# Loading the expert weights of a mixture-of-experts layer two experts to a DMA

## The chip, the cores and the metric

The kernel runs on one core of one Trainium2 chip. The metric is the device time of one execution in microseconds (us); the time of a kernel is the median of its runs.

## The reference, cut to what matters

One decoder layer on 1024 tokens (4 x 256) of width 256: linear attention with 32 heads, cross-attention with 8 heads, then a mixture of 64 experts. Only the last part meets the change:

```
scores = softmax(x @ gate_weight.T)            # 1024 tokens x 64 experts
topk_w, topk_i = top 6 of the 3 best groups of 8 experts
slot = flat * C + minimum(pos, C - 1)          # C = 96 places per expert
buf  = zeros(E * C, H).at[slot].set(x[tok]).reshape(E, C, H)
g    = einsum('ech,emh->ecm', buf, Wg)         # H = 256, M = 176
u    = einsum('ech,emh->ecm', buf, Wu)
out  = einsum('ecm,ehm->ech', silu(g) * u, Wd)
y    = sum over the 6 of out[slot] * topk_w
x    = x + y + shared expert
```

So each of the 64 experts has its own Wg, Wu (together 352 KB in the kernel's layout) and Wd (176 KB), each used once.

## The kernel before, in words

The kernel is one program with the order of every engine written out by hand; engines meet through counting semaphores. It runs through attention (weights streamed in four groups), cross-attention, the gate and the shared expert, and then the expert loop, over e = 0 to 63.

In the expert loop each engine has its own part of the work of expert e:

- POOL (GpSimd) issues two indirect DMAs per expert. `gather(e)` (L541) brings 96 rows of 256 floats of the normalized tokens from DRAM into `xe`; `scatter(e)` (L547) writes the 96 weighted output rows `oe` to `y_rows` in DRAM. The first 8 gathers come ahead, then POOL alternates: `scatter(e)`, `gather(e + 8)`. A scatter waits for `oe_moved` of its expert, so the gather behind it waits too.
- PE (TensorE) does, per turn e of its loop: `gate_up(e + 2)` (L1353, 2 matmuls written, 4 in the trace), `transpose_tokens(e + 3)` (L1345, needs gather e + 3), `transpose_hidden(e + 1)` (L1361) and `down(e)` (L1369). `gate_up` waits for the semaphore of its weights (L1349), `down` for its own (L1365).
- DVE moves the transposed tokens and multiplies, ACT does the Silu (L738), moves the hidden rows (L743) and scales the output into `oe` (L748).
- SP (SyncE) loads the weights. `wgu_s` and `wd_s` are rings of `RING` = 8 places. `load_expert(e)` (L356 to L360) waits until `gate_up(e - 8)` is done, issues the DMA of Wg and Wu (L358), waits until `down(e - 8)` is done and issues the DMA of Wd (L360). Each place has a semaphore of its own for either ring. SP takes these steps in order: the load of Wg and Wu of expert e + 1 stands behind the wait for `down(e - 8)`.

The first 8 experts' weights are loaded early in attention (L362), between the zeroing of `y_rows` (L353) and the loop that loads the later groups of attention weights (L364). The other 56 are loaded from L400 on, as the expert loop frees the places. At the end SP waits for all scatters, loads `over_s` and the rows of `y_rows`, and DVE sums the six rows of each token (L1074).

SP's DMAs are one queue (q1 in the profile), POOL's indirect DMAs another (q0); both are carried by the same 16 DMA engines.

Of the kernel before, what the change touches and what calls it, by code (L numbers as in the profile page):

```python
# [14 lines left out]
P = 128  # L15
# [7 lines left out]
B, S, D = 4, 256, 256  # L23
T = B * S
TILES = T // P
KT = D // P
# [9 lines left out]
E = 64  # L36
# [4 lines left out]
M = 176  # L41
MH = M // 2
# [3 lines left out]
RING = 8  # L46
# [25 lines left out]
def at_least(eng, sem, value):  # L72

    if not isinstance(value, int) or value > 0:
        eng.wait_ge(sem, value)
# [17 lines left out]
def decoder_layer(nc, x_in, ctx_in, wq_in, wk_in, wv_in, wo_in, bo_in, gate_in, wgu_in, wd_in, sgu_in, sd_in, out):  # L93
    ctx = ExitStack()
    with ctx:
        def sb(name, shape, dt=F32):
            return ctx.enter_context(nc.sbuf_tensor(name, shape, dt))

        def sem(name):
            return ctx.enter_context(nc.semaphore(name))  # L100
# [36 lines left out]
        wgu_s = sb("wgu_s", [P, RING, KT * 2 * M])  # L137
        wd_s = sb("wd_s", [MHP, RING, 2 * D])
# [119 lines left out]
            chosen_ready pairs_ready at_ready tab_made tab_read xeT_made xeT_moved gu_made silu_done he_ready heT_made heT_moved  # L258
            oe_made oe_moved over_made out_ready out_stored over_loaded""".split()
        s = {n: sem(n) for n in names}  # L260
        wgu_loaded = [sem(f"wgu_loaded{i}") for i in range(RING)]
        wd_loaded = [sem(f"wd_loaded{i}") for i in range(RING)]
        gathered = [sem(f"gathered{i}") for i in range(RING)]
        scattered = [sem(f"scattered{i}") for i in range(RING)]
        y_loaded = [sem(f"y_loaded{i}") for i in range(YRING)]
# [45 lines left out]
        def _(sp):  # L311
# [41 lines left out]
                    sp.dma_start(y_rows[(2 * j + i) * rows:(2 * j + i + 1) * rows, :].rearrange("(p k) n -> p (k n)", p=P),  # L353
                                 zeros[:, :]).then_inc(s["y_zeroed"], 16)

            def load_expert(e):  # L356
                at_least(sp, s["gu_made"], e - RING + 1)
                sp.dma_start(wgu_s[:, e % RING, :], wgu_in[e]).then_inc(wgu_loaded[e % RING], 16)  # L358
                at_least(sp, s["oe_made"], e - RING + 1)
                sp.dma_start(wd_s[0:MH, e % RING, :], wd_in[e]).then_inc(wd_loaded[e % RING], 16)  # L360

            for e in range(RING):  # L362
                load_expert(e)
            with sp.Fori(2, GROUPS) as g:  # L364
                load_group(g)

# [30 lines left out]
            sp.wait_ge(s["xn_ready"], 3 * TILES)  # L397
            for j in range(TILES):
                sp.dma_start(h_rows[j * P:(j + 1) * P, :], xn_s[:, j, :]).then_inc(s["h_stored"], 16)
            for e in range(RING, E):  # L400
                load_expert(e)

            for i in range(RING):
                sp.wait_ge(scattered[i], 16 * TURNS)
# [674 lines left out]
        def _(pe):  # L1079
# [266 lines left out]
                ins.then_inc(s["xeT_made"], 1)  # L1346

            def gate_up(e):
                pe.wait_ge(wgu_loaded[e % RING], e // RING * 16 + 16)  # L1349
                pe.wait_ge(s["xeT_moved"], e + 1)  # L1350
                at_least(pe, s["he_ready"], e - 1)
                for k in range(KT):
                    ins = pe.matmul(ps[0:CAP, e % 2, 0:2 * M], xeT[:, e % 2, k, :], wgu_s[:, e % RING, k * 2 * M:(k + 1) * 2 * M],  # L1353
                                    start=(k == 0), stop=(k == KT - 1))
                ins.then_inc(s["gu_made"], 1)
# [6 lines left out]
                ins.then_inc(s["heT_made"], 1)  # L1362

            def down(e):
                pe.wait_ge(wd_loaded[e % RING], e // RING * 16 + 16)  # L1365
                pe.wait_ge(s["heT_moved"], e + 1)
                at_least(pe, s["oe_moved"], e - 1)
                for k in range(2):
                    ins = pe.matmul(ps[0:CAP, 4 + e % 2, 0:D], heT[:, e % 2, k, :], wd_s[:, e % RING, k * D:(k + 1) * D],  # L1369
                                    start=(k == 0), stop=(k == 1))  # L1370
                ins.then_inc(s["oe_made"], 1)
# [18 lines left out]
            for e in range(3):  # L1390
                transpose_tokens(e)
                if e:
                    gate_up(e - 1)
            transpose_hidden(0)
            for e in range(E):
                if e + 2 < E:
                    gate_up(e + 2)
                if e + 3 < E:
                    transpose_tokens(e + 3)
                if e + 1 < E:  # L1400
                    transpose_hidden(e + 1)
                down(e)
# [42 lines left out]
```

## Time and profile before

| | us |
|---|---|
| median of 3 runs | 651.41 |
| lowest and highest of them | 648.62, 651.5 |
| own time of the profiled execution | 649.25 |
| its span | 647.5 |

Share of the span that each engine is busy: PE 83%, DVE 42%, ACT 38%, POOL 40% (without the issuing of DMAs that the page does not count). The profiled execution lies 2.16 us under the median, and its span is 1.75 us shorter than its own time. The expert loop lies between about 444 us (first gather) and 611 us (end of the last scatter's issue); the final sums take the rest, to 647.5 us.

The profile is read by stage: what ends last in the expert loop is what the change can touch, together with the stretch near 49 us in which the first 8 experts are loaded.

### The profile page before, as it was taken

The numbers are of one execution on the slowest core, as the hardware profiler recorded it, in microseconds if no ns is written. First come the engines' busy times: TensorE is split into PE (matmuls) and PEld (weight loads), VectorE is DVE, ScalarE is ACT, GpSimd is POOL, SyncE is SP. The second block draws the span as 40 slices with busy tenths as digits, with TensorE's granted clock in tenths as the row PEclk, the third lists the DMA queues.
The fourth block names the chain that finished last, engine by engine and source line by source line (L and its number), as shares of the span: only waits on it lengthen the run. The fifth ranks groups of instructions, "written<-read, shape, count | busy, mean of one in ns | idle before, by whom it ended". The sixth has DMA issues, their size and how long they took to land.

```text
span 647.5 us, 10006 instructions
## 1 busy us (share of the span) xinstructions
PE 537.9 (83%) x3350; PEld 409.0 (63%) x3350; DVE 270.9 (42%) x626; ACT 245.4 (38%) x569; POOL 258.2 (40%) x243
## 2 busy tenths in 40 slices
PE   2999999999999999626768599876999999999540
PEld 1878878888888888515545466665666566666330
DVE  5233313331333043668787468811222222222188
ACT  2532443243334323068786323200444444444300
POOL 2730221021102100047886014464677777777300
PEclk9999999999999999956685679977999999999955
DMA  8289321002000000074410100001899999998293
GB/s 266 91 327 317 103 70 33 29 30 68 0 0 0 0 0 1 15 223 105 115 49 0 46 20 1 1 0 47 246 291 290 280 258 296 279 288 282 78 331 120
DMA packets 43576, 80.86 MB, mean 125 GB/s; under 512 B 5899, under 2 KB 19445, under 8 KB 43541
## 3 DMA queue, kind: packets, MB, share of 16 engines
q1 hardware_dynamic: 37397, 68.34, 33.9%
q0 software_dynamic: 6144, 12.08, 6.5%
q8 instruction: 19, 0.31, 0.2%
q14 instruction: 16, 0.13, 0.1%
HBM read 65.18 MB, written 15.73 MB: 125 GB/s over the span
## 4 chain that ended last, share of the span: by engine, by line
PE 63%; DVE 12%; DMA 10%; issue 6%; ACT 4%; POOL 3%; SPq 2%; DVEq 0%; POOLq 0%; ACTq 0%
PE ps L1102 25%; PE ps L1353 8%; DMA xe<-h_rows,src_row 7%; PE ps L1369 6%; PE ps L1148 5%; DVE ysum L1074 3%; PE ps L1135 3%; PE ps L1245 2%; PE ps L1296 2%; PE ps L1257 2%; DVE aT_lo L842 2%; PE ps L1380 2%; PE ps L1157 2%; PE ps L1345 2%; PE ps L1311 2%
## 5 line engine op out<-in xcount | busy, mean ns | idle before, releaser
L435 POOL TENSOR_TENSOR w_lo<-w_raw,w_hi 128x1024 fp32r<-128x1024 f32 x16 | 38.1, 2391 | 172.4 <-ACT w_hi L580 172.4
L1353 PE MATMUL ps<-wgu_s,xeT 128*96 128x352 f32 x256 | 87.9, 466 | 0.0
L541 POOL DMA_INDIRECT xe<-h_rows,src_row x64 | 62.5, 976 | 32.1 <-issue 13.4
L1047 DVE COPY xeT<-ps 128x192 f32<-128x192 f32 x64 | 22.9, 358 | 121.3 <-PE ps L1345 121.3
L547 POOL DMA_INDIRECT y_rows<-oe,dst_row x64 | 60.3, 942 | 25.0 <-ACT oe L748 14.9
L1369 PE MATMUL ps<-wd_s,heT 96*96 96x256 f32 x256 | 65.7, 380 | 0.0
L1353 PEld LDWEIGHTS ps<-wgu_s,xeT 128*96 128x96 f32 x256 | 42.2, 166 | 24.2 <-issue 1.1
L1102 PE MATMUL ps<-w_hi,xT_hi 128*128 128x512 f32 x128 | 53.6, 419 | 0.0
L1102 PE MATMUL ps<-w_hi,xT_lo 128*128 128x512 f32 x128 | 50.3, 393 | 0.0
L1102 PE MATMUL ps<-w_lo,xT_hi 128*128 128x512 f32 x128 | 50.0, 391 | 0.0
L1245 PE MATMUL ps<-ident,p_s 128*128 128x128 f32 x128 | 27.2, 351 | 25.6 <-DVE pT_s L908 16.1
L485 POOL TENSOR_TENSOR p_s<-p_s,prs 128x512 f32<-128x512 f32 x32 | 38.7, 1209 | 18.8 <-DVE prs L902 18.8
L608 ACT ACTIVATE k_s<-ps 128x512 f32<-128x512 f32 x32 | 19.1, 598 | 70.8 <-PE ps L1102 70.8
L477 POOL TENSOR_TENSOR k_st<-k_raw,k_st 32x512 fp32r<-32x512 f32 x16 | 21.0, 1315 | 58.1 <-ACT k_st L644 58.1
L748 ACT ACTIVATE oe<-ps,w_slot 96x256 f32<-96x256 f32 x64 | 30.1, 470 | 34.9 <-PE ps L1369 34.9
L842 DVE TENSOR_TENSOR aT_lo<-ps,aT_hi 128x512 fp32r<-128x512 f32 x32 | 22.1, 692 | 45.7 <-ACT aT_hi L592 45.7
L1369 PEld LDWEIGHTS ps<-wd_s,heT 96*96 96x96 f32 x256 | 36.7, 163 | 6.9 <-issue 0.2
L738 ACT ACTIVATE he_a<-ps 96x176 f32<-96x176 f32 x64 | 20.0, 313 | 53.8 <-PE ps L1353 53.8
L1245 PEld LDWEIGHTS ps<-ident,p_s 128*128 128x128 f32 x128 | 18.5, 179 | 31.8 <-POOL p_s L485 17.2
L1102 PE MATMUL ps<-w_hi,aT_hi 128*128 128x256 f32 x128 | 38.5, 301 | 0.0
L603 ACT ACTIVATE qT<-ps 128x512 f32<-128x512 f32 x32 | 19.2, 599 | 47.1 <-PE ps L1102 47.1
L819 DVE COPY kv_s<-ps 64x260 f32<-64x260 f32 x32 | 13.6, 426 | 55.5 <-PE ps L1135 55.3
(165 smaller groups left out, 1181.6 us busy)
## 6 DMA issues: line engine op xcount, KB each, us to landing
wgu_s<-in_wgu SPq DMA_DIRECT2D x64, 352.0 KB, 11.8
wd_s<-in_wd SPq DMA_DIRECT2D x64, 176.0 KB
y_rows<-zeros SPq DMA_DIRECT2D x16, 384.0 KB, 6.1
y_t<-y_rows SPq DMA_DIRECT2D x8, 768.0 KB, 5.2
k_raw<-in_ctx SPq DMA_DIRECT2D x24, 128.0 KB, 2.6
q_raw<-q_rows SPq DMA_DIRECT2D x24, 128.0 KB, 2.9
w_raw<-in_wq SPq DMA_DIRECT2D x4, 512.0 KB, 6.4
w_raw<-in_wk SPq DMA_DIRECT2D x4, 512.0 KB, 3.8
```

Of the source, the lines that this page charges most:

```text
L435: pool.tensor_tensor(w_lo[:, part, :], w_raw[:, part, :], w_hi[:, part, :].bitcast(F32), ALU.subtract).then_inc(s["w_lo_ready"], 1)
L485: pool.tensor_tensor(p_s[:, i, :, :], p_s[:, i, :, :], inverse, ALU.mult).then_inc(s["p_normed"], 1)
L541: pool.indirect_dma_start(xe[:, e % RING, :], None, h_rows, bass.IndirectOffsetOnAxis(ap=src_row[:, e:e + 1], axis=0), bounds_check=row_bo ...
L547: pool.indirect_dma_start(y_rows, bass.IndirectOffsetOnAxis(ap=dst_row[:, e:e + 1], axis=0), oe[:, e % RING, :], None, bounds_check=y_boun ...
L748: nc.scalar.mul(oe[:, e % RING, :], ps[0:CAP, 4 + e % 2, 0:D], w_slot[:, e:e + 1]).then_inc(s["oe_moved"], 1)
L842: nc.vector.tensor_tensor(aT_lo[:, :, cols], ps[:, AT, :].rearrange("p (a n) -> p a n", a=PAIRS), aT_hi[:, :, cols].bitcast(F32), ALU.subt ...
L1047: nc.vector.tensor_copy(xeT[:, e % 2, :, :].rearrange("p k n -> p (k n)"), ps[:, 2, 0:KT * CAP]).then_inc(s["xeT_moved"], 1)
L1102: ins = pe.matmul(bank, lhsT, rhs, start=(n == 0), stop=(n == 3 * len(pairs) - 1))
L1148: ins = pe.matmul(ps[:, HO + p // 2, (p % 2) * w:(p % 2 + 1) * w], qT[:, p, (b * TB + t) * P:(b * TB + t + 1) * P], kv_s[:, p, :, :].rearr ...
L1245: ins = pe.transpose(ps[:, PT, q * P:(q + 1) * P], p_s[:, h % PRING, m, k * P:(k + 1) * P], ident[:, :])
L1353: ins = pe.matmul(ps[0:CAP, e % 2, 0:2 * M], xeT[:, e % 2, k, :], wgu_s[:, e % RING, k * 2 * M:(k + 1) * 2 * M], start=(k == 0), stop=(k = ...
L1369: ins = pe.matmul(ps[0:CAP, 4 + e % 2, 0:D], heT[:, e % 2, k, :], wd_s[:, e % RING, k * D:(k + 1) * D], start=(k == 0), stop=(k == 1))
```

## The change

The weights of experts 2p and 2p + 1 lie side by side in DRAM, for each partition (`wgu` goes from 64 x 128 x 704 floats to 32 x 128 x 2 x 704). One DMA fills two neighbouring places of the ring: 704 KB for Wg and Wu, 352 KB for Wd. A DMA is issued when both places are free, that is when the second of the two experts that held them is done. Two places share one semaphore.

```
-        wgu_loaded = [sem(f"wgu_loaded{i}") for i in range(RING)]
-        wd_loaded = [sem(f"wd_loaded{i}") for i in range(RING)]
+        wgu_loaded = [sem(f"wgu_loaded{i}") for i in range(RING // 2)]
+        wd_loaded = [sem(f"wd_loaded{i}") for i in range(RING // 2)]
...
-            def load_expert(e):
-                at_least(sp, s["gu_made"], e - RING + 1)
-                sp.dma_start(wgu_s[:, e % RING, :], wgu_in[e]).then_inc(wgu_loaded[e % RING], 16)
-                at_least(sp, s["oe_made"], e - RING + 1)
-                sp.dma_start(wd_s[0:MH, e % RING, :], wd_in[e]).then_inc(wd_loaded[e % RING], 16)
-
-            for e in range(RING):
-                load_expert(e)
+            def load_experts(pair):
+
+                e, i = 2 * pair, 2 * pair % RING
+                at_least(sp, s["gu_made"], e + 1 - RING + 1)
+                sp.dma_start(wgu_s[:, i:i + 2, :], wgu_in[pair]).then_inc(wgu_loaded[i // 2], 16)
+                at_least(sp, s["oe_made"], e + 1 - RING + 1)
+                sp.dma_start(wd_s[0:MH, i:i + 2, :], wd_in[pair]).then_inc(wd_loaded[i // 2], 16)
+
+            for pair in range(RING // 2):
+                load_experts(pair)
...
-            for e in range(RING, E):
-                load_expert(e)
+            for pair in range(RING // 2, E // 2):
+                load_experts(pair)
...
-                pe.wait_ge(wgu_loaded[e % RING], e // RING * 16 + 16)
+                pe.wait_ge(wgu_loaded[e % RING // 2], e // RING * 16 + 16)
...
-                pe.wait_ge(wd_loaded[e % RING], e // RING * 16 + 16)
+                pe.wait_ge(wd_loaded[e % RING // 2], e // RING * 16 + 16)
...
-        "wgu": gu.reshape(E, 2 * M, KT, P).transpose(0, 3, 2, 1).reshape(E, P, KT * 2 * M),
+        "wgu": gu.reshape(E // 2, 2, 2 * M, KT, P).transpose(0, 4, 1, 3, 2).reshape(E // 2, P, 2, KT * 2 * M),
```

`wd` is laid out anew in the same way: E // 2 x 88 partitions x 2 x 512 floats. Per partition one expert's Wg and Wu are 704 floats (2816 bytes) and its Wd 512 floats (2048 bytes); side by side they are 5632 and 4096 bytes.

## Rows read from the trace of the kernel before

**Rows 1.** The page's chain of waits: shares of the span by line.
```profile
PE ps L1102 25%; PE ps L1353 8%; DMA xe<-h_rows,src_row 7%; PE ps L1369 6%; PE ps L1148 5%; DVE ysum L1074 3%; PE ps L1135 3%; PE ps L1245 2%; PE ps L1296 2%; PE ps L1257 2%; DVE aT_lo L842 2%; PE ps L1380 2%; PE ps L1157 2%; PE ps L1345 2%; PE ps L1311 2%
```

**Rows 2.** Waits of the expert loop, 445 to 612 us: total, times, longest.
```profile
PE ps L1345 <- DMA xe<-h_rows,src_row: 7.0, 7, 4.7
PEld ps L1353 <- issue: 1.1, 4, 0.3
```

**Rows 3.** POOL's two lines: duration min/median/max ns, first and last start, landing.
```profile
L541 POOL DMA_INDIRECT xe<-h_rows,src_row x56: 968/973/979, 457.5 to 596.5; - x56
...
DMA to landing us min/median/max: 5.4/6.7/7.5
...
L547 POOL DMA_INDIRECT y_rows<-oe,dst_row x64: 918/942/962, 456.2 to 609.9; - x64
```

**Rows 4.** Timeline of the loop's end: start us, us, engine, line [idle before].
```profile
586.38 0.97 POOL L541 DMA_INDIRECT xe<-h_rows,src_row  x1 [0.30 <-PE ps L1345]
...
587.42 0.33 SPq L358 DMA_DIRECT2D wgu_s<-in_wgu  x1
...
593.47 0.38 PE L1345 MATMUL ps<-ident,xe 96*128 96x96 f32 x2 [0.48 <-DMA xe<-h_rows,src_row]
...
594.92 0.47 ACT L748 ACTIVATE oe<-ps,w_slot 96x256 f32<-96x256 f32 x1 [0.55 <-PE ps L1369]
...
596.49 0.97 POOL L541 DMA_INDIRECT xe<-h_rows,src_row  x1 [0.30 <-PE ps L1345]
...
597.30 0.47 ACT L748 ACTIVATE oe<-ps,w_slot 96x256 f32<-96x256 f32 x1 [0.55 <-PE ps L1369]
597.77 0.95 POOL L547 DMA_INDIRECT y_rows<-oe,dst_row  x1 [0.31 <-ACT oe L748]
...
601.87 1.35 PE L1353 MATMUL ps<-wgu_s,xeT 128*96 128x352 f32 x4
...
603.05 0.33 PE L1345 MATMUL ps<-ident,xe 96*128 96x96 f32 x2
...
609.86 0.92 POOL L547 DMA_INDIRECT y_rows<-oe,dst_row  x1 [0.30 <-issue]
```

**Rows 5.** Busy time of the engines from 456 to 597.5 us, granted clock, DMA.
```profile
456.00:597.50 141.50, 139.50 (x685) 89.95 (x684) 34.27 (x114) 62.36 (x171) 107.35 (x112) 1.00 0.96 282
```

**Rows 6.** Tile wgu_s: all its loads, then those of two stretches with landing.
```profile
L358 SPq DMA_DIRECT2D wgu_s<-in_wgu x64: 328/331/1061, 49.2 to 589.8; - x64
...
L358 SPq DMA_DIRECT2D wgu_s<-in_wgu x3: 335/339/353, 451.0 to 458.2; - x3
DMA to landing us min/median/max: 3.1/3.6/4.0
...
L358 SPq DMA_DIRECT2D wgu_s<-in_wgu x4: 330/330/331, 562.1 to 569.8; - x4
DMA to landing us min/median/max: 13.5/13.7/13.8
```

**Rows 7.** SP's own waits over the span: total, times, longest.
```profile
SPq L360 <- PE ps L1369: 99.8, 56, 4.1
```

**Rows 8.** DMA queues from 445 to 610 us: packets, MB, share of 16 engines.
```profile
q1 hardware_dynamic: 13608, 30.28, 61.3%
q0 software_dynamic: 6048, 11.88, 25.3%
```

**Rows 9.** DMA queues from 64 to 72 us, then from 614.5 to 617.5 us.
```profile
q1 hardware_dynamic: 830, 1.73, 71.5%
...
q1 hardware_dynamic: 220, 0.92, 86.1%
```

**Rows 10.** Tile xe, 445 to 460 us: gathers before the weight loads begin.
```profile
L541 POOL DMA_INDIRECT xe<-h_rows,src_row x9: 963/965/1212, 443.9 to 457.5; - x9
DMA to landing us min/median/max: 2.7/2.9/4.0
```

More of the change, by code:

```diff
@@ L1432 @@
         "gate": by_rows(L0_ffn_gate_weight),
-        "wgu": gu.reshape(E, 2 * M, KT, P).transpose(0, 3, 2, 1).reshape(E, P, KT * 2 * M),
-        "wd": np.asarray(L0_ffn_Wd).transpose(0, 2, 1).reshape(E, 2, MH, D).transpose(0, 2, 1, 3).reshape(E, MH, 2 * D),
+        "wgu": gu.reshape(E // 2, 2, 2 * M, KT, P).transpose(0, 4, 1, 3, 2).reshape(E // 2, P, 2, KT * 2 * M),
+        "wd": np.asarray(L0_ffn_Wd).transpose(0, 2, 1).reshape(E, 2, MH, D).transpose(0, 2, 1, 3).reshape(E // 2, 2, MH, 2 * D).transpose(0, 2, 1, 3),
         "sgu": np.concatenate([by_rows(L0_ffn_Sg), by_rows(L0_ffn_Su)], axis=2),
```

## The prediction

> **What bounds the kernel now.** The chain of waits over the whole span comes first: the expert loop stands in it with PE's lines 1353 and 1369 and with the gathers' DMA; the weight loads do not stand in it at all [rows 1]. The rest of the span (attention, cross-attention, the shared expert, the final sums) has no load that the change touches, so only the loop is costed, apart from the first 8 experts' loads.
>
> The loop's waits come next. PE waits for a gather 7 times, 7.0 us in all, and what stands ahead of L1353 is 1.1 us of issue, so no weight load was late [rows 2]. Who makes the gathers late? The view of POOL's lines says: its first scatter starts at 456.2 us and its last gather at 596.5 us [rows 3]. Between them lie 56 scatters of 0.942 us and 55 gathers of 0.973 us with 0.30 us ahead of each [rows 3, 4], so 56 x 1.242 + 55 x 1.273 = 139.6 us, in a stretch of 140.3 us. POOL has less than 1 us of slack there: it issues one scatter and one gather each 2.52 us without a rest. PE without a stall needs 2.38 us for an expert (the outputs of two experts at 594.92 and 597.30 us [rows 4]). **So the loop runs at POOL's pace of issue,** and PE, 139.5 us busy of 141.5 [rows 5], spends what it has in hand on waiting for POOL. The granted clock is 1.00 there (2.4 GHz), with no step to gain.
>
> The third thing near its limit is the DMA: 0.96 of the 16 engines' time, 282 GB/s [rows 5]. A load of Wg and Wu lands after 3.6 us at the loop's start and after 13.7 us at 562 to 570 us [rows 6]: in some 44 experts the weights fall 10.1 us behind their issue, and the ring's depth swallows that. Gathers land after 2.9 us ahead of the weight loads [rows 10] and after 6.7 us beside them [rows 3].
>
> **The change part by part.**
>
> SP's issues. 64 of the 128 weight issues go, of some 0.33 us each [rows 6]. SP waited 99.8 us for L1369 at L360 [rows 7]; it has time for them. Nothing waits for SP's issue as such: 0 us. The first four pairs are still issued from 49 us on [rows 6], some 400 us before their first use, and what follows them on SP's queue is moved by a few tenths: 0 us.
>
> When a load is issued. SP takes its waits in order. Before, the output of expert e - 8 released Wd of e and, right behind it, Wg and Wu of e + 1. After, the output of e - 7 releases Wd of e and e + 1, then Wg and Wu of e + 2 and e + 3. So Wd of an even expert goes one expert (2.52 us) later, Wd of an odd one and Wg and Wu of an even one at the same time, Wg and Wu of an odd one 2.52 us earlier. The one with least in hand is Wg and Wu of the even expert: issued at the same time, but complete only when the odd one's 352 KB are in as well. These are two thirds of an expert's weights, so at the loop's pace 0.67 x 2.52 = 1.7 us more. The lead: expert 62's load was issued at 587.42 us and its matmuls began at 601.87 us [rows 4], 14.4 us. The worst landing was 13.7 us [rows 6], so 15.4 us with nothing gained on the DMA: 1.0 us late, for a few experts near 565 us. What hides it: the output of expert 56 is done at 594.92 + 0.47 us and POOL's scatter of it starts at 597.77 us [rows 4], 2.4 us later. A PE that comes 1.0 us later still finds POOL late. Cost 0; if that cover is gone, 1 us for each pair until the backlog shrinks, some 3 us. Wd of an even expert has 7 experts of lead, over 16 us, and is ahead of the late load in the queue: 0.
>
> The DMA engines' time. Bytes stay; in q1 there are 13608 packets for 56 experts [rows 8], 243 each: 128 + 88 rows, and 27 more that carry no weights. Two experts as one would make 6804. What a packet of twice the size saves no row shows at these sizes, so two rows bound it. The weights alone cost 71.5% x 16 x 8 us / 1.73 MB = 52.9 us of an engine per MB, the rows of 6144 bytes that the final sums load 86.1% x 16 x 3 / 0.92 = 44.9 [rows 9]. For the 0.54 MB of an expert that is 28.6 or 24.3 us of one engine, over 16 engines 1.79 or 1.52: 0 to 0.27 us per expert, 0 to 15 us over 56. I take the middle, some 7 us of DMA time, as the packets come near the larger size. **None of it is loop time by itself,** as the DMA does not end last; it shrinks the 10.1 us of backlog.
>
> The Trainium skill (DMA: Bandwidth & Descriptors, Why small descriptors are slow) puts the overhead of a packet at about 3 cycles beside one per 32 bytes; as an estimate that is 91 cycles for 2816 bytes and 179 for 5632, so 1.6% saved, near the lower bound of the rows. By it the backlog would stay near 9 us, and the loop's time would be the same, since POOL still sets it.
>
> The gathers. They share the engines with the packets that double. Their wait beside the weights is 6.7 - 2.9 = 3.8 us [rows 3, 10]. Below: with less backlog it falls to the 5.4 us of the fastest landing [rows 3]. Above: it doubles with the packets, 10.5 us. What can be borne: from a gather's landing to the output of that turn 1.45 us (593.47 to 594.92), 0.47 us for ACT, 0.2 for the semaphore, 0.95 and 0.31 us for the scatter, together 3.4 us [rows 4], and gather e + 8 follows output e, which is five turns ahead of the turn that needs it. POOL gives 5 x 2.52 = 12.6 us, so a landing of up to 9.2 us costs nothing. I take 6.5 us, nearest to now: the backlog that makes gathers wait becomes shorter, the single packet longer.
>
> The tail. The last gather is issued at 596.49 us by POOL's pace and its tokens are transposed at 603.05 us [rows 4], 6.6 us later. Behind it PE has two more experts and POOL its last scatters. With 5.4 us in its place PE ends 1.1 us sooner. POOL bounds it: after the gather 8 scatters follow, 7 x 1.24 us from 597.77 us, so the last one starts at 606.5 us at the earliest and not at 609.86 us [rows 4]: 3.4 us is the most that the whole change can give.
>
> Sum: 0 + 0 + 0 - 1.0 us in the tail. The profiled execution took 649.25 us (span 647.5 and 1.75 around it), which would be 648.3 us; the median shown is 2.16 us above it, and I forecast the median: 651.41 - 1.0, **about 650.4 us**. A measurement here tells a change of some 0.5%, 3.3 us, from none, so this is no change.
>
> **The rivals.**
>
> *Gathers behind long packets (slower).* At 10.5 us of landing a turn takes (3.4 + 10.5) / 5 = 2.78 us, 0.26 us more than POOL's 2.52; times 56 is 14.6 us. It decides from a landing of 9.2 us on. But a slower turn also lets the DMA catch up, and then the gathers wait less, so the loop would settle where the DMA has no backlog: the 10.1 us that the ring swallowed become loop time, less what the DMA saves. Price 3 to 10 us, I take 6: 657 us. For it: gathers already went from 2.9 to 6.7 us by such packets. Against: they stopped near 7 us while the weights' landing went on to 13.7 us, so they do not wait for the whole backlog. The Trainium skill (DMA: Bandwidth & Descriptors, Queues, rings and completion order) says that a DMA engine goes round its queues and changes only after a whole packet, which speaks for this rival: a gather's share would stand behind twice the bytes. The rise from 2.9 to 6.7 us agrees with sharing of that kind, but no row shows what doubles.
>
> *The DMA was the brake (faster).* If the 15 us of DMA time come and gathers land in 2.9 us, PE's stalls go. For it: the DMA's 0.96. Against: POOL's issue without rest, which leaves 3.4 us: 648.0 us, just beyond what can be told.
>
> *Weights late.* If the packets save nothing and POOL's 2.4 us of cover are used up by later gathers, the 1.0 us per pair shows: some 3 us, 654 us.
>
> *The two places are not one packet.* If each partition's run is still cut per expert, q1 keeps 56 x 216 packets with weights; then only order and completion differ: 651.4 us.
>
> **How the numbers follow.** Forecast 0.60, gathers behind long packets 0.20, DMA the brake 0.08, weights late 0.07, no longer packets 0.05. Faster by over 0.5%: 0.07 of the brake and 0.03 of the forecast's own scatter, 0.10. Slower by over 0.5%: 0.18 of the long packets, 0.03 of late weights, 0.01 of the forecast: 0.22. Within 0.5%: 0.68. Most of the chance lies with no change; the forecast's own range is 648.5 to 653. The range reaches down by the runs' scatter (2 to 3 us, 648.62 to 651.5) below the brake's 648.0, to 646.5, and up past the slower rival's middle, to 658.5; the rival's far end and the rest, some 0.14, are left out.
>
> **What would show it.** Right: POOL's first scatter and last gather still about 140 us apart; q1 with about 6804 packets and 30.28 MB in the loop; gathers landing in 6 to 7 us; PE's wait for gathers near 7 us; loads of Wg and Wu landing below 14.4 us. Long packets: gathers landing at 9 us or more, POOL's idle time ahead of L547 put down to ACT in full microseconds, the distance of first scatter and last gather over 143 us. The brake: gathers near 3 us and the last scatter at 606 to 607 us. Late weights: a wait of L1353 or L1369 for a DMA of wgu_s or wd_s, at even experts alone. The forecast is wrong if that distance changes by over 3 us, or if time moves outside the loop.

## The result and the profile after

| | before | changed |
|---|---|---|
| median of 20 runs, us | 651.49 | 653.66 |
| lowest to highest, us | 648.55 to 655.27 | 648.99 to 663.21 |
| profiled execution's span, us | 647.5 | 651.0 |

The ratio is 1.0041, with a 95% interval of 1.0022 to 1.006: slower, by less than the 0.5% of the prediction, but clear of no change, and on the other side of the forecast's -1.0 us. A ratio here leaves out executions over 1.5% above the fastest of their kernel, so a kernel that itself scatters that far (e1, e11, e14) can have a lower ratio than its medians give.

In the changed kernel the lines from the loads on have numbers higher by 2: the gathers are L543, the scatters L549, the loads of Wg and Wu L360, their matmuls L1355. POOL's two lines with durations and landing, which answer to [rows 3]:

```profile
L543 POOL DMA_INDIRECT xe<-h_rows,src_row x57: 964/976/986, 455.1 to 598.7; - x57
...
DMA to landing us min/median/max: 4.4/6.7/8.1
```

```profile
L549 POOL DMA_INDIRECT y_rows<-oe,dst_row x64: 920/945/965, 458.3 to 613.3; - x64
```

First scatter to last gather is 598.7 - 458.3 = 140.4 us, where it was 140.3: POOL's pace is as before, and gathers land after 6.7 us as before. The stretch's engines and the queues of the loop, which answer to [rows 5, 8]:

```profile
458.30:598.70 140.40, 137.92 (x674) 88.32 (x672) 33.68 (x112) 61.72 (x169) 106.64 (x111) 1.00 0.94 283
```

```profile
q1 hardware_dynamic: 6804, 30.28, 59.6%
q0 software_dynamic: 6110, 12.04, 23.4%
```

q1 has the 6804 packets that two experts in one packet make, half of the 13608 of [rows 8]. Their time did not fall: 59.6% x 16 x 170 us / 30.28 MB = 53.5 us of an engine per MB (the view covers 445 to 615 us), before 61.3% x 16 x 165 / 30.28 = 53.4. The further profiles of the two kernels, e15 and e16, give 54.0 (60.1% of 170 us) and 54.4 (62.4% of 165 us) in the same way. The loop's waits and the late loads' landing, which answer to [rows 2, 6]:

```profile
PE ps L1347 <- DMA xe<-h_rows,src_row: 8.3, 9, 4.7
...
PEld ps L1355 <- issue: 0.9, 3, 0.3
```

```profile
L360 SPq DMA_DIRECT2D wgu_s<-in_wgu x6: 327/328/334, 564.7 to 590.1; - x6
DMA to landing us min/median/max: 9.5/10.9/11.4
```

In this execution no weights are late and the landing is even shorter than the 13.7 us of [rows 6]. What differs lies elsewhere: 2.1 us ahead of the first scatter (458.3 against 456.2) and 1.2 us behind the last gather (14.6 against 13.4 us to the last scatter). One profile of each kernel would have blamed those two places; the experiments do not bear that out.

### The profile page after: what moved, and what is told of

Its sections match the earlier page's. It is cut to its first block, busy times and chain, and to the rows that moved or that the text cites. A ratio compares the mean times of both kernels' runs of the same rounds, so it can differ in the third digit from the quotient of the medians.

```text
span 651.0 us, 9942 instructions
## 1 busy us (share of the span) xinstructions
PE 538.5 (83%) x3350; PEld 410.9 (63%) x3350; DVE 271.3 (42%) x626; ACT 245.3 (38%) x569; POOL 258.8 (40%) x243
## 4 chain that ended last, share of the span: by engine, by line
PE 62%; DVE 12%; DMA 10%; issue 6%; POOL 3%; ACT 3%; SPq 2%; DVEq 0%; POOLq 0%; ACTq 0%
PE ps L1104 25%; PE ps L1355 8%; DMA xe<-h_rows,src_row 7%; PE ps L1371 6%; PE ps L1150 5%; DVE ysum L1076 3%; PE ps L1137 3%; PE ps L1247 2%; PE ps L1298 2%; DVE aT_lo L844 2%; PE ps L1259 2%; PE ps L1159 2%; PE ps L1382 2%; DVE mx L917 2%; PE ps L1347 2%
## 5 line engine op out<-in xcount | busy, mean ns | idle before, releaser
L1355 PE MATMUL ps<-wgu_s,xeT 128*96 128x352 f32 x256 | 87.8, 465 | 0.0
L543 POOL DMA_INDIRECT xe<-h_rows,src_row x64 | 62.6, 978 | 31.8 <-issue 13.4
L549 POOL DMA_INDIRECT y_rows<-oe,dst_row x64 | 60.4, 944 | 26.1 <-ACT oe L750 13.6
L1355 PEld LDWEIGHTS ps<-wgu_s,xeT 128*96 128x96 f32 x256 | 42.1, 166 | 24.1 <-issue 0.9
L1347 PEld LDWEIGHTS ps<-ident,xe 96*128 96x128 f32 x128 | 16.1, 145 | 33.8 <-DMA xe<-h_rows,src_row 20.4
```

Of the source, the lines that this page charges most:

```text
L543: pool.indirect_dma_start(xe[:, e % RING, :], None, h_rows, bass.IndirectOffsetOnAxis(ap=src_row[:, e:e + 1], axis=0), bounds_check=row_bo ...
L549: pool.indirect_dma_start(y_rows, bass.IndirectOffsetOnAxis(ap=dst_row[:, e:e + 1], axis=0), oe[:, e % RING, :], None, bounds_check=y_boun ...
L1347: ins = pe.transpose(ps[:, 2, k * CAP:(k + 1) * CAP], xe[:, e % RING, k * P:(k + 1) * P], ident[0:CAP, 0:CAP])
```

## The experiments

Each was timed in several executions against the kernel before, on the same chip, and profiled once; e15 and e16 are one execution each. The table has the parts of the profiled loops. With the gathers ahead (e11, e12, e18) the stretch from first scatter to last gather holds 53 of each in place of 56, which at POOL's pace is 53 x 1.242 + 52 x 1.273 = 132.0 us; there it does not stand for a quicker POOL.

| | ratio, 95% interval | first gather, us | first scatter to last gather | last gather to last scatter |
|---|---|---|---|---|
| before, first profile | | 443.9 | 140.3 | 13.4 |
| changed, first profile | 1.0041 [1.0022, 1.006] | 445.9 | 140.4 | 14.6 |
| e1 changed again | 1.0005 [0.9976, 1.0034] | 446.7 | 140.1 | 14.4 |
| e2 pairs in the loop alone | 1.0067 [1.0033, 1.0101] | 446.9 | 143.0 | 16.1 |
| e3 pairs for the first 8 alone | 1.0014 [0.9999, 1.0029] | 446.1 | 140.2 | 13.5 |
| e4 layout alone | 0.9999 [0.9971, 1.0026] | 443.8 | 140.2 | 14.0 |
| e5 released by pairs, short packets | 1.0047 [1.002, 1.0073] | 446.9 | 140.4 | 13.5 |
| e6 loads of Wg and Wu first | 1.005 [1.0017, 1.0083] | 444.7 | 140.3 | 14.4 |
| e7 pairs, 10 places | 1.0001 [0.9978, 1.0025] | 444.1 | 140.1 | 15.7 |
| e8 no loads in the loop | 0.9915 [0.9892, 0.9939] | 445.7 | 140.3 | 9.9 |
| e9 as e5, own semaphores | 1.0041 [1.0019, 1.0062] | 445.7 | 141.1 | 16.4 |
| e10 single loads, 7 places | 1.004 [1.0017, 1.0062] | 446.8 | 140.3 | 13.2 |
| e11 gathers ahead | 0.9964 [0.9937, 0.9991] | 447.6 | 132.7 | 16.8 |
| e12 pairs, 10 places, gathers ahead | 0.999 [0.9961, 1.0019] | 446.7 | 132.5 | 16.3 |
| e13 single loads, 6 places | 1.0054 [1.0019, 1.009] | 443.4 | 144.3 | 16.1 |
| e14 pairs, 6 places | 1.0127 [1.0035, 1.022] | 446.7 | 150.6 | 16.6 |
| e15 changed, third profile | | 444.8 | 143.6 | 15.6 |
| e16 before, second profile | | 443.4 | 140.1 | 16.6 |
| e17 single loads, 10 places | 0.9985 [0.9963, 1.0006] | 443.6 | 140.1 | 13.7 |
| e18 e17, gathers ahead | 0.9915 [0.9881, 0.9949] | 443.7 | 132.7 | 13.5 |

**Which part of the change.** e1 is the change as it is. e2 and e3 do one part each, out of the paired layout, e4 neither:

```
e2:  first 8:  sp.dma_start(wgu_s[:, e % RING, :], wgu_in[e // 2][:, e % 2, :])   loop: load_experts(pair)
e3:  first 8:  load_experts(pair)   loop: the single load
e4:  the single load in both
```

> The changed kernel as it is, for a second profile by stage. In the first one the first scatter started 2.1 us later than before (458.3 against 456.2 us), first scatter to last gather was as before (140.4 against 140.3 us) and last gather to last scatter 1.2 us longer (14.6 against 13.4 us). Theory A, the loss is made in the loop's tail: 1.0 us or more there again, and nothing steady ahead of the loop. Theory B, the loss is made ahead of the loop, by the first 8 experts' loads of long packets: 1.5 us or more ahead of the first scatter again. Ratio about 1.004 under both.

> Pairs in the expert loop alone; the first 8 experts are loaded one by one, out of the paired layout. Theory A (tail of the loop): ratio 1.003 to 1.005, last gather to last scatter 1.0 us or more over the kernel before. Theory B (first loads): ratio 0.999 to 1.001, first scatter at 456 to 457 us.

> Pairs for the first 8 experts alone; the loop loads one expert at a time, out of the paired layout. Theory A: ratio 0.999 to 1.001, the loop's parts as in the kernel before. Theory B: ratio 1.003 to 1.005, first scatter 1.5 us or more late.

> The paired layout in DRAM with every load of one expert, as in the kernel before: packets of 2816 and 2048 bytes, now from rows that lie 5632 and 4096 bytes apart. Theories A and B both: ratio 0.999 to 1.001. A third, that the place of the rows in DRAM costs: ratio 1.002 or more, and the loads land later than the 13.7 us of before at their worst.

The pairs in the loop cost (e2). Those of the first loads (e3) and the layout (e4) show no cost, but their intervals reach 1.0029 and 1.0026, so a small one is not excluded. Theory B, that the loss is made by the first loads, falls: e2 loads these one by one and loses all the same. The 2 us ahead of the loop look like scatter: the first gather started at 443.4 to 447.6 us in these profiles, at 446.8 and 447.6 in e10 and e11, which have no pairs, and at 444.8 in e15, which is the changed kernel. Theory A does not hold as put either: e16, the kernel before, took 16.6 us from last gather to last scatter, e3 13.5. e1 by itself tells nothing, since its interval holds both 1.0 and the lower part of that of the first measurement (its medians, 652.32 against 650.39 us, make 1.0030). e2's profile showed something else, a wait that stands in no other profile up to there, total, times and longest, on PE and on its weight load:

```profile
PEld ps L1361 <- DMA wgu_s<-in_wgu: 9.0, 9, 2.0
...
PE ps L1361 <- DMA wgu_s<-in_wgu: 5.0, 7, 1.6
```

That is the rival "weights late" (theory C below). The other candidate was the rival of gathers behind long packets (theory D).

**Packets, order or lead.** e5 keeps the release by pairs and undoes the long packets; e6 moves the load of the next pair's Wg and Wu ahead of the wait for Wd's place; e7 has 10 places in the weights' rings; e8 leaves out the loads of the loop, so that every expert computes with weights of the first eight.

```
e5:  for k in range(2): sp.dma_start(wgu_s[:, i + k, :], wgu_in[pair][:, k, :]).then_inc(wgu_loaded[i // 2], 16)
e6:  load_gate_up(pair + 1); load_down(pair)
e7:  WRING = 10 for wgu_s, wd_s, their semaphores and waits
e8:  no load_experts(pair) behind the first four
```

> Loads are released by pairs as in the change, but each pair is two DMAs of one expert, so the packets are 2816 and 2048 bytes again. Theory C, late weights: a pair is complete 1.7 us later and uses up what the loads of Wg and Wu had in hand whenever the DMA is slow; ratio 1.002 to 1.007 and single runs above 656 us, as with long packets. Theory D, gathers behind long packets: ratio 0.999 to 1.001, gathers landing at no more than 7.5 us.

> Pairs with long packets; SP issues the load of Wg and Wu of the next pair ahead of the wait for Wd's place, so it goes out about 1 us sooner and has 352 KB less ahead of it. Theory C: no wait of PE for wgu_s, few runs above 655 us, ratio 0.999 to 1.002. Theory D: nothing changes, ratio 1.003 to 1.006 with gathers landing at 8 us or more near the end.

> Pairs with long packets and 10 places in the rings of the weights instead of 8: each load has two experts (5 us) more of lead. Theory C: ratio 0.998 to 1.001, no wait for weights, no runs above 655 us. Theory D: the DMA has as much to carry and as long packets, so ratio 1.003 to 1.006. First scatter to last gather stays at 140 us under both, as POOL sets that.

> The 56 loads of Wg, Wu and Wd in the loop are left out, and every expert uses the weights of one of the first 8: the work and the time of all else stay. If POOL's issue sets the loop's pace, first scatter to last gather stays at 139 to 141 us though gathers land near 3 us, and the whole is at most 3.4 us faster (ratio 0.994 to 1.000). If the DMA is the brake, the loop falls to PE's 2.38 us an expert: 8 us or more faster, ratio 0.988 or less.

Short packets cost the same, 1.0047, and the gathers landed within 7.0 us there: the cost does not need the long packets, and theory D falls. e5 has a small handicap of its own, one more issue ahead of an even expert's Wg and Wu: from the issue of expert 10's load to its matmuls it is 13.3 us in e5 and 13.7 us in the changed kernel.

With two places more the cost is not seen, 1.0001 with packets as long as in the changed kernel: that is what theory C expects and D does not. e7 alone is weak evidence, as the changed kernel itself read 1.0005 in e1. Nor did all come as C expected: its profile has one wait of PE for wgu_s, 0.5 us at expert 62, and one run took 655.37 us. Two more places also load two more experts ahead of the loop and leave 54 in it in place of 56; these runs do not part that from the longer lead.

e6 missed what C expected: 1.005 in place of 0.999 to 1.002. Its profile shows no wait for wgu_s, but 0.5 us of PE's weight loads for wd_s, whose loads it puts back; whether that makes its cost was not settled.

e8 tests the prediction's first step. The gathers' and scatters' lines:

```profile
L541 POOL DMA_INDIRECT xe<-h_rows,src_row x64: 963/975/1212, 445.7 to 598.4; - x64
...
DMA to landing us min/median/max: 2.6/2.7/3.8
```

```profile
L547 POOL DMA_INDIRECT y_rows<-oe,dst_row x64: 918/945/965, 458.1 to 608.3; - x64
```

With the DMA relieved, gathers land after 2.7 us, and yet first scatter to last gather is 598.4 - 458.1 = 140.3 us, to a tenth what it was: POOL's issue sets that stretch. The tail falls from 13.4 to 9.9 us, by 3.5, where 3.4 was worked out as the most. The ratio, 0.9915, is 5.5 us and so more than that bound, and below the 0.994 expected. The profiled execution of before lay 2.24 us under the median of its 20 runs, so others probably carry a loss that it does not show; e16 shows one such.

**How often, and how it looks.** e15 and e16 are further profiles of the two kernels.

> The changed kernel, a third profile. If the time ahead of the loop belongs to the change, the first gather starts at 445.9 us or later again; if it is scatter, it may lie anywhere from 443.8 to 447.6 us, where those of the other kernels lay. Last gather to last scatter 14 us or more if the tail's 1 us belongs to the change.

> The kernel before, a second profile. If the time ahead of the loop belongs to the change, the first gather starts at 444 us again; if scatter, anywhere from 443.8 to 447.6. Last gather to last scatter 13.2 to 13.8 us if the tail's 1 us belongs to the change.

The changed kernel, in an execution of 655.37 us: the waits for weights, the loads' landing, and PE's matmuls on wgu_s with the idle time ahead of them.

```profile
PEld ps L1355 <- DMA wgu_s<-in_wgu: 9.6, 11, 1.8
PE ps L1347 <- DMA xe<-h_rows,src_row: 6.7, 7, 4.7
...
PE ps L1355 <- DMA wgu_s<-in_wgu: 4.7, 7, 1.4
```

```profile
L360 SPq DMA_DIRECT2D wgu_s<-in_wgu x6: 327/330/339, 560.2 to 587.1; - x6
DMA to landing us min/median/max: 15.8/16.3/17.0
```

```profile
581.70 1.42 PE L1355 MATMUL ps<-wgu_s,xeT 128*96 128x352 f32 x4 [0.51 <-DMA wgu_s<-in_wgu]
...
584.16 1.35 PE L1355 MATMUL ps<-wgu_s,xeT 128*96 128x352 f32 x4
...
588.10 1.42 PE L1355 MATMUL ps<-wgu_s,xeT 128*96 128x352 f32 x4 [1.39 <-DMA wgu_s<-in_wgu]
...
590.55 1.35 PE L1355 MATMUL ps<-wgu_s,xeT 128*96 128x352 f32 x4
...
593.49 1.42 PE L1355 MATMUL ps<-wgu_s,xeT 128*96 128x352 f32 x4 [0.39 <-DMA wgu_s<-in_wgu]
...
595.95 1.35 PE L1355 MATMUL ps<-wgu_s,xeT 128*96 128x352 f32 x4
```

The kernel before, in an execution of 651.86 us, the same three views:

```profile
PEld ps L1353 <- DMA wgu_s<-in_wgu: 7.2, 13, 1.1
...
PE ps L1353 <- DMA wgu_s<-in_wgu: 1.9, 6, 0.7
```

```profile
L358 SPq DMA_DIRECT2D wgu_s<-in_wgu x11: 330/331/969, 561.7 to 588.2; - x11
DMA to landing us min/median/max: 15.3/15.8/16.3
```

```profile
569.17 1.42 PE L1353 MATMUL ps<-wgu_s,xeT 128*96 128x352 f32 x4 [0.27 <-DMA wgu_s<-in_wgu]
...
572.06 1.42 PE L1353 MATMUL ps<-wgu_s,xeT 128*96 128x352 f32 x4 [0.27 <-DMA wgu_s<-in_wgu]
...
574.99 1.42 PE L1353 MATMUL ps<-wgu_s,xeT 128*96 128x352 f32 x4 [0.30 <-DMA wgu_s<-in_wgu]
```

In both kernels a load that lands after 15 to 17 us is later than its lead of 14.4 us. In the kernel before, PE then waits 0.2 to 0.7 us, and its weight loads wait at each expert from 49 to 61; in the changed one PE waits 0.4 to 1.4 us at even experts, the first of each pair, and never at the other. In e15 the wait reaches POOL: first scatter to last gather is 143.6 us, and a scatter of POOL now waits for the output (ACT) of a turn in which weights were late:

```profile
563.70 0.94 POOL L549 DMA_INDIRECT y_rows<-oe,dst_row  x1 [0.66 <-ACT oe L750]
...
569.37 0.94 POOL L549 DMA_INDIRECT y_rows<-oe,dst_row  x1 [0.93 <-ACT oe L750]
```

In e16 that stretch stays at 140.1 us and the loss lies behind it: 16.6 us from last gather to last scatter, against 13.4.

**Is it the lead?** e9 gives each place its own semaphore under e5's release; e10, e13 and e17 are the kernel before with 7, 6 and 10 places; e14 is the changed kernel with 6.

```
e9:   ...then_inc(wgu_loaded[i + k], 16)   and   pe.wait_ge(wgu_loaded[e % RING], e // RING * 16 + 16)
e10:  WRING = 7     e13, e14:  WRING = 6     e17:  WRING = 10
```

> Loads released by pairs as two DMAs of one expert each (as e5), but each place has its own semaphore, so the even expert waits for its own 352 KB alone. Theory C1, that what costs is that a pair is complete only with its second half: ratio 0.999 to 1.002, no run above 656 us. Theory C2, that what costs is the release by pairs (loads in lumps, Wd of the even expert 2.5 us later): ratio 1.003 to 1.006 as in e5.

> The kernel before with 7 places in the weights' rings instead of 8: every load has one expert (2.5 us) less of lead, packets and semaphores as before. If lateness of the weights is what costs (theory C), a shorter lead costs without any pairing: ratio 1.004 to 1.012, PE waiting for wgu_s in a profile or single runs above 656 us. If it takes pairs (long packets, lumps): ratio 0.999 to 1.001.

> The kernel before with 6 places in the weights' rings: two experts (5 us) less of lead, 9.4 us in place of 14.4. Lead is the cause: loads that land in 10 to 13 us are late, PE waits for wgu_s in the profile, ratio 1.010 to 1.025, well over the 1.004 of seven places. Lead is not the cause: 1.004 or less, no waits for wgu_s.

> The changed kernel with 6 places. Lead is the cause: pairing costs more the shorter the lead is, so ratio 1.02 to 1.05 and more than e13, with waits for wgu_s of 10 us and more, at even experts. Lead is not the cause: the ratio to e13 stays 1.004.

> The kernel before with 10 places: two experts (5 us) more of lead, loads of one expert. If lateness costs the kernel before as well: ratio 0.996 to 0.999 and no wait of 0.5 us or more for wgu_s. If it costs only pairs: 0.999 to 1.001.

Theory C1 falls: with its own semaphore the even expert is still late (1.0041, and in its profile PE waits for wgu_s 12 times, 3.8 us in all, at even experts alone), so the release by pairs is enough without a common completion. Whether that completion adds something the intervals of e5 and e9 do not tell, and e9 has the 0.4 us less of lead that e5 has. A shorter lead costs without any pairs, 1.004 with 7 places and 1.0054 with 6; the second is less than the 1.010 expected, and e10's profile shows no wait for wgu_s, while e13's does. With 6 places the medians say that pairs cost much more than single loads: e14 takes 664.55 us (1.022 of the kernel before), e13 654.61 (1.007). By the ratios, 1.0127 and 1.0054, the intervals overlap, and e14 has four executions and a ratio under the 1.02 expected. All its waits are at even experts. The waits in e13 and e14:

```profile
PE ps L1354 <- DMA wgu_s<-in_wgu: 3.5, 11, 0.5
```

```profile
PE ps L1356 <- DMA wgu_s<-in_wgu: 11.6, 15, 1.8
```

With 10 places and single loads no wait for weights is left, and the median is 649.05 us against 650.51; the interval of e17 reaches 1.0006, so a gain is likely and not shown.

**A version that beats both.** e11 moves POOL's limit in the kernel before, e12 in e7, e18 in e17:

```
-            for e in range(RING):
+            for e in range(RING + 3):
                 gather(e)
...
-                if e + RING < E:
-                    gather(e + RING)
+                if e + RING + 3 < E:
+                    gather(e + RING + 3)
```

> The kernel before, with POOL's gathers three experts further ahead of the scatters (11 gathers first, then scatter e, gather e + 11). POOL issues 3 x 1.27 = 3.8 us of its work earlier, in the 2.3 us in which it waits for the first output and behind the last gather. If POOL's issue sets the loop's pace: last scatter 2 to 5 us earlier, ratio 0.993 to 0.997. If the weights' DMA sets it: 0.999 to 1.003, as a faster loop only runs into late weights.

> Pairs, 10 places (e7), and the gathers three experts further ahead (e11). With both limits moved, the loop comes nearer to PE's 2.38 us an expert: ratio 0.990 to 0.996 if POOL's issue and the weights' lead were all that held it; 0.998 to 1.002 if the DMA itself cannot carry 0.74 MB in less than 2.52 us.

> e17 with the gathers three experts further ahead (as e11). If the lead was what held e11 back (PE waited there for wgu_s): ratio 0.990 to 0.995, under e11's 0.9964. If the DMA as a whole holds it: 0.996 to 0.999.

e11 is faster by its ratio, though its medians, 649.67 and 650.08 us, lie close. PE waited for wgu_s in it, 1.5 us over 4 times: PE's turns are quicker and the lead shorter, 13.7 us from issue to matmuls up to expert 43, where the kernel before mostly has 14 to 15. e18 adds the two places and has no such wait. POOL's gathers in it, the last of them 5.9 us earlier than in the first profile of before:

```profile
L542 POOL DMA_INDIRECT xe<-h_rows,src_row x64: 961/973/1212, 443.7 to 590.6; - x64
```

It takes 643.71 us by its median, 0.9915 of the kernel before with an interval below 0.995, and is faster than the changed kernel by the same measure. e12, which is e18 with pairs, reaches only 0.999 and PE waits 1.3 us for wgu_s in it, at experts 54 and 56. Its expectation put such a ratio down to a DMA that cannot carry the loads in time; e18 carries the same bytes without a wait, so it is rather the pairs that cost with 10 places too, once POOL no longer hides them. e18 lies within the 0.990 to 0.995 expected if the lead was what held e11 back.

## Why the prediction was wrong

*What bounds the loop.* Right in e8 and in the profiled executions without late weights at 8 places: 140 us, POOL's issue. Incomplete: the lead of the weights stood so close behind it that it decides in some executions of the kernel before as well (e16). The 10.1 us in some 44 experts that the text has the weights fall behind are 0.23 us for each expert; a backlog that grows so comes near the lead late in the loop, where PE's waits begin, at expert 40 in e15 and 49 in e16.

*SP's issues* at 0 us: nothing in the runs speaks against it. The first loads were costed at nothing; e3 agrees, and e4 shows none for the layout, both within intervals that reach 1.0029 and 1.0026.

*When a load is issued* is **the step that failed**. It counted the even expert's load as 15.4 us against a lead of 14.4, saw that this is too late, and set it to 0 with POOL's 2.4 us as cover. Two things were wrong in it. The 13.7 us were the worst landing of one execution, not of the kernel: e16 has 16.3 us without any pairs, e15 17.0. And the cover is one stock on which all waits draw: the waits recur at every pair, seven times and 4.7 us in e15, which is more than 2.4. Soon behind the last gather no cover is left at all; already in the kernel before, POOL's scatters wait for the outputs there:

```profile
602.81 0.92 POOL L547 DMA_INDIRECT y_rows<-oe,dst_row  x1 [1.47 <-ACT oe L748]
```

The term, set to 0, is +2.7 us by the ratio (0.41% of 651.49) and 2.2 by the medians. That is near the 3 us that the text gives for a lost cover, and the rival "weights late" had 654 us where 653.66 were measured. In part that is luck: the rival had the cover used up by later gathers, and these landed as before; the waits themselves used it up. The range held the measured time only because it reached up to the rival of long packets, which did not come.

The mechanism that the step gave, completion with the second half, is not needed, as e9 shows: the release by pairs, with the 0.4 us less of lead said above, costs without it. Why the first of a pair is late even by itself stays open. Its bytes stand behind the same bytes as before, and it goes out as early: expert 10's load is issued at 458.23 us and used at 471.97 in the kernel before, at 460.28 and 474.00 in the changed one, 13.7 us in both.

*The DMA engines' time* was mis-sized: the middle of the bounds, 7 us saved, where 53.4 and 53.5 us per MB (54.4 and 54.0 in e16 and e15) make nothing. The estimate from the Trainium skill (DMA: Bandwidth & Descriptors, Why small descriptors are slow), 1.6%, lay near the lower bound, and the measurement is nearer to it than to the middle taken. The backlog that was to shrink did not do so reliably: loads landed after 10.9 us in the first profile of the changed kernel and after 16.3 in e15.

*The gathers* were taken at 6.5 us and landed after 6.7. The rival of long packets is refuted by e5 and by that landing: packets of twice the size did not double the wait of 3.8 us. The Trainium skill (DMA: Bandwidth & Descriptors, Queues, rings and completion order) has a DMA engine drain a whole packet of one queue before it turns to the next; the 6.7 us of landing with either size give no sign that such a turn became longer.

*The tail* was to give 1.0 us. In the profiles of the changed kernel it took 14.4 to 15.6 us, in the two of the kernel before 13.4 and 16.6: nothing gained, and its scatter is wider than the term. Of the forecast's marks, POOL's 140 us, the 6804 packets and the gathers were there; the mark of late weights, waits at even experts alone, is absent from the first profile and from e1 and plain in e2, e9 and e15.

Open besides: why the DMA carries the same loads faster in one execution than in the next, and e6's cost.

## What to carry to other kernels

Releasing a ring's places in groups can make loads late where the lead has little to spare, as fewer places can; compare the lead with the slowest landing in several executions, not with the worst in one profile. Set a cover against the sum of the waits that will draw on it, not against one of them. Where one engine's issue hides a second limit, move both: alone, gathers ahead gave 0.9964 and two more places 0.9985, together 0.9915.

## What was not expected of the hardware

Packets of 5632 and 4096 bytes took as long per MB as those of 2816 and 2048 beside the same gathers, 53.5 and 53.4 us of an engine (54.0 and 54.4 in the second profiles read this way). The landing of the same loads in the same stretch differed from execution to execution far more than the total time did: 9.5 to 11.4 us in one execution of the changed kernel, 15.8 to 17.0 in another, with totals of 652.82 and 655.37 us.
